# Second attention phase with exchanged sides of the weighing; third phase with its scales taken off GpSimd

**Profile.** The page is one execution under the profiler, slowest core; times in us unless marked ns, Lnnn a source line. Parts: engine busy times, 40 slices in busy tenths (PEclk is TensorE's granted clock), DMA queues, the critical chain, the costliest instruction groups (busy, mean ns, idle before and its releaser), DMA issues. The chain is left out here.

```text
span 1762.3 us, 48545 instructions
## 1 busy us (share of the span) xinstructions
PE 1399.1 (79%) x17186; PEld 1176.7 (67%) x17186; DVE 1065.4 (60%) x3173; ACT 764.5 (43%) x2096; POOL 616.7 (35%) x853
## 2 busy tenths in 40 slices
PE   5899388799999999999489973534992999995570
PEld 4787378677778777887369843534991777774560
DVE  4788442256666666657537666752555999984322
ACT  2556154344343433343026515422442888883230
POOL 1465400312222432422430067572007456435006
PEclk9999599899999999999699995666996999996895
DMA  9930111210000100000013335211322211110123
GB/s 337 377 112 15 40 45 43 76 62 15 16 11 15 33 21 10 29 14 8 16 59 101 88 72 176 59 53 55 96 80 56 86 39 46 33 27 25 56 63 95
DMA packets 126074, 117.19 MB, mean 67 GB/s; under 512 B 23824, under 2 KB 114832, under 8 KB 124560
## 3 DMA queue, kind: packets, MB, share of 16 engines
q1 hardware_dynamic: 111104, 87.71, 15.8%
q0 software_dynamic: 12288, 25.19, 4.9%
q10 hardware_dynamic: 2448, 1.19, 0.3%
HBM read 67.61 MB, written 46.42 MB: 65 GB/s over the span
## 5 line engine op out<-in xcount | busy, mean ns | idle before, releaser
L247 POOL DMA_INDIRECT slots<-rows,dest x192 | 189.4, 986 | 79.3 <-issue 53.3
L1779 PE MATMUL l1a_t_ps<-l1a_ctx,s_l1a_w_k 128*128 128x128 f32 x1024 | 122.5, 279 | 0.0
L1779 PEld LDWEIGHTS l1a_t_ps<-l1a_ctx,s_l1a_w_k 128*128 128x128 f32 x1024 | 119.7, 196 | 1.6 <-issue 1.6
L1761 PE MATMUL l1a_vo_ps<-s_l1a_w_v,l1a_ctx 128*64 128x512 f32 x512 | 116.9, 598 | 0.0
L503 POOL DMA_INDIRECT l3a_y_back<-answers,back x64 | 64.2, 1004 | 135.7 <-DMA answers<-y_sb 119.7
L2684 ACT ACTIVATE l3a_probs<-l3a_s_ps,l3a_least 128x128 f32<-128x128 f32 x384 | 102.6, 408 | 1.9 <-DVE l3a_least L2757 1.9
L1988 DVE TENSOR_TENSOR l1a_o_sb<-l1a_vo_ps,l1a_inv 128x512 f32<-128x512 f32 x64 | 41.1, 684 | 90.1 <-PE l1a_vo_ps L1801 89.9
L2577 PEld LDWEIGHTS l3a_t_ps<-ident,l3a_probs 128*128 128x128 f32 x512 | 60.8, 149 | 36.2 <-issue 21.0
L2677 ACT ACTIVATE l3a_pt<-l3a_t_ps 128x512 f32<-128x512 f32 x128 | 71.3, 609 | 27.2 <-PE l3a_t_ps L2577 26.0
L2757 DVE TENSOR_REDUCE l3a_least<-l3a_s_ps 128x8 f32<-128x1024 f32 x64 | 74.7, 1210 | 9.0 <-PE l3a_s_ps L2590 8.9
L2577 PE MATMUL l3a_t_ps<-ident,l3a_probs 128*128 128x128 f32 x512 | 74.2, 290 | 6.2 <-DVE l3a_v_all L2773 5.3
(11 more groups left out here) (473 smaller groups left out, 3853.0 us busy)
## 6 DMA issues: line engine op xcount, KB each, us to landing
slots<-l0a_zeros SPq DMA_DIRECT2D x8, 2112.0 KB, 13.7
xs<-slots SPq DMA_DIRECT2D x220, 64.0 KB, 1.8
answers<-y_sb SPq DMA_DIRECT2D x52, 256.0 KB, 2.3
l0a_ctx<-in_ctx_t SPq DMA_DIRECT2D x32, 128.0 KB, 7.4
l1a_ctx<-in_ctx_t SPq DMA_DIRECT2D x32, 128.0 KB
l2d_ctx<-in_ctx_tok SPq DMA_DIRECT2D x8, 512.0 KB, 4.5
slots<-rows,dest POOLq DMA_INDIRECT x192, 2.2
l3a_v_all<-in_l3a_ctx_v SPq DMA_DIRECT2D x64, 36.0 KB
```

Source lines behind the costliest of these rows:

```text
L247: core.nc.gpsimd.indirect_dma_start(core.slots[:, :], bass.IndirectOffsetOnAxis(ap=core.dest[:, k, i:i + 1], axis=0), self.rows[:, b % ROW ...
L1761: mm = mmul(vo_ps[h * S:(h + 1) * S, b, :, :], ctx_sb[:, i % SLOTS, half, b * S:(b + 1) * S], io["w_v"][:, half, h * 512:(h + 1) * 512], s ...
L1779: mm = mmul(bank_of("keys", i, half)[:, c * P:(c + 1) * P], io["w_k"][:, part, col:col + P], ctx_sb[:, i % SLOTS, part, :], start=(part == ...
```

**Timings so far.**

- Time, median of 3 runs: 1765.02 us (1762.16 to 1765.84)
- The profiled execution: its own time, its span: 1764.12 us, 1762.3 us
- TensorE (PE), weight loads (PEld): 1399.1 us (79%), 1176.7 us (67%)
- VectorE (DVE), ScalarE (ACT), GpSimd (POOL): 1065.4 us (60%), 764.5 us (43%), 616.7 us (35%)

**Reference program.**

```python
def _L1_xattn_ref(x, context, Wq, Wkv, null_kv, Wout, ln_scale, ln_bias):   # 16 heads of 64
    q = _split_heads(jnp.einsum('bnd,df->bnf', x, Wq))
    k, v = jnp.split(jnp.einsum('bmc,cf->bmf', context, Wkv), 2, axis=-1)
    k, v = (_split_heads(k), _split_heads(v))
    k = jnp.concatenate((nk, k), axis=-2)          # nk, nv: one null key and value for all
    v = jnp.concatenate((nv, v), axis=-2)
    attn = jax.nn.softmax(jnp.einsum('bhid,bhjd->bhij', q * scale, k), axis=-1)
    out = jnp.einsum('bhij,bhjd->bhid', attn, v)
    out = jnp.einsum('bnf,fd->bnd', out.transpose(0, 2, 1, 3).reshape(b, -1, INNER), Wout)
    return _layernorm(out) * ln_scale + ln_bias

def _L1_ffn_ref(x, Wg, W1, W2, W3, Ws1, Ws2, Ws3):     # 8 experts, the best 2 of each token
    top_logits, idx = jax.lax.top_k(xf @ Wg, 2)
    ...
    y = y + (silu(xf @ Ws1) * (xf @ Ws2)) @ Ws3        # the shared expert, for every token

def _L2_xattn_ref(embeds, patch_embeds, patch_lens, W_in, b_in, g_res, g_init):
    h = jnp.einsum('bld,ed->ble', rmsnorm(embeds, g_res), W_in) + b_in
    return _hnet_depool(h, rmsnorm(patch_embeds, g_init), patch_lens)
```

**Modification.** In the second attention the weighing has values as the weights that are loaded and turned probabilities as the moving side, so that its result is already head dimensions by tokens: `turn_o` and its two fills of the turning banks go, and ScalarE moves the result to `ot`, now of two buffers, adding the null value as a bias. With it goes the matmul that added the null value's row. VectorE divides the probabilities before they are turned (`scale_p`) and no longer the result (`scale_o`). In the depooling the scales of a row come by ScalarE's root and a reciprocal on VectorE, not by a power on GpSimd, and VectorE takes a gathered group in just ahead of its norm. In all three tiled attentions the routing's window of the last tile moves behind the tiles, and in the last two steps GpSimd sends no rows to slots. `front` is 4, not 3.

```diff
-    LAST_WINDOW = TILES + 4
+    FIRST_LATE, LAST_WINDOW = TILES - 1, TILES + 4
...
-            if i >= TILES:
+            if i >= self.FIRST_LATE:
...
     def after_pe(self, pe):
-        for i in range(TILES, self.LAST_WINDOW):
+        for i in range(self.FIRST_LATE, self.LAST_WINDOW):
...
-        for i in self.scatter_ready(j, most):
+        for i in self.scatter_ready(j, most if j < TILES - 2 else 0):
...
             def turn_p(j, half):
-                pe.wait_ge(done["exped"], at["exped"] + 2 * j + 2)
+                pe.wait_ge(done["p_scaled"], at["p_scaled"] + 2 * j + half + 1)
...
-                pe.wait_ge(done["o_ready"], at["o_ready"] + 2 * (i - 2) + b + 1)
+                pe.wait_ge(done["ot_ready"], at["ot_ready"] + 2 * (i - 2) + b + 1)
...
-            def turn_o(i, half):
-                pe.wait_ge(done["o_ready"], at["o_ready"] + 2 * i + 2)
-                bank_free("result", i, half)
-                for c in range(HALF):
-                    mm = nc.tensor.transpose(bank_of("result", i, half)[:, c * P:(c + 1) * P],
-                                             o_sb[:, half * HALF + c, :, :], core.ident[:, :])
-                mm.then_inc(done["filled"], 1)
...
             def weigh_v(j):
                 pe.wait_ge(*emptied("probs", j, 1))
                 pe.wait_ge(done["v_ready"], at["v_ready"] + 2 * min(j + 2, TILES))
-                pe.wait_ge(done["o_ready"], at["o_ready"] + 2 * j)
-                for c in range(PAIRS1):
-                    for h in range(2):
-                        rows = slice(h * S, (h + 1) * S)
-                        for b in range(2):
-                            cols = slice(b * S, (b + 1) * S)
-                            mm = mmul(vo_ps[cols, h, c, :], pt[rows, c, cols], v_sb[rows, j % 2, b, c, :],
-                                      start=True, stop=True)
+                pe.wait_ge(done["ot_ready"], at["ot_ready"] + 2 * j)
+                for m in range(HALF):
+                    for b in range(2):
+                        for c in (2 * m, 2 * m + 1):
+                            for h in range(2):
+                                rows, half = slice(h * S, (h + 1) * S), h ^ (c % 2)
+                                cols = slice(b * S, (b + 1) * S)
+                                to = slice(m * P + b * S, m * P + (b + 1) * S)
+                                mm = mmul(o_ps[half * S:(half + 1) * S, h, to], v_sb[rows, j % 2, b, c, :],
+                                          pt[rows, c, cols], start=True, stop=True)
                 mm.then_inc(done["pv_done"], 1)
 
             def final(i):
                 pe.wait_ge(done["add_step"], at["add_step"] + Y_STEPS * (i - 1) + 1)
-                dispatch.window_pe(pe, i)
+                if i < dispatch.FIRST_LATE:
+                    dispatch.window_pe(pe, i)
                 y = y_ps[:, 0:D]
-                mmul(y, core.top_row[:, :], row[:, :], start=True, stop=False)
-                for c in range(PAIRS1):
-                    if c % HALF == 0:
-                        pe.wait_ge(*emptied("result", i, c // HALF))
-                    mm = mmul(y, ot[:, c, :], io["w_o"][:, c, :], start=False, stop=(c == PAIRS1 - 1))
+                for h in range(2):
+                    pe.wait_ge(done["ot_ready"], at["ot_ready"] + 2 * i + h + 1)
+                    for m in range(HALF):
+                        mm = mmul(y, ot[:, i % 2, h, m, :], io["w_o"][:, h * HALF + m, :], start=(h + m == 0),
+                                  stop=(h * HALF + m == PAIRS1 - 1))
...
-            for c in range(PAIRS1):
-                mm = mmul(y_ps[0:1, 0:D], io["null_v"], io["w_o"][:, c, :], start=(c == 0), stop=(c == PAIRS1 - 1))
-            mm.then_inc(done["setup"], 1)
-            pe.wait_ge(done["cleared"], at["cleared"] + 1)
...
-            def ot_out(i, half):
-                act_eng.wait_ge(*filled("result", i, half))
-                act_eng.wait_ge(done["final"], at["final"] + i)
-                A.activation(ot[:, half_of(half), :], bank_of("result", i, half), ACT.Copy)\
-                    .then_inc(done["emptied"], 1)
+            def ot_out(i, h):
+                act_eng.wait_ge(done["pv_done"], at["pv_done"] + i + 1)
+                act_eng.wait_ge(done["final"], at["final"] + i - 1)
+                A.activation(ot[:, i % 2, h, :, :].rearrange("p m t -> p (m t)"), o_ps[:, h, :], ACT.Identity,
+                             bias=io["null_v"]).then_inc(done["ot_ready"], 1)
...
+                if tile(j - 1):
+                    ot_out(j - 1, 0)
+                    ot_out(j - 1, 1)
                 if tile(j):
                     pt_out(j, 0)
                     pt_out(j, 1)
...
                     exps(j + 1, 0)
                     exps(j + 1, 1)
                     null_exp(j + 1)
-                if tile(j - 1):
-                    ot_out(j - 1, 0)
-                    ot_out(j - 1, 1)
...
-            def scale_o(j):
-                dve.wait_ge(done["pv_done"], at["pv_done"] + j + 1)
-                dve.wait_ge(done["inv_ready"], at["inv_ready"] + j + 1)
-                dve.wait_ge(*filled("result", j - 1, 1))
-                for h in range(2):
-                    V.tensor_tensor(o_sb[:, :, h, :], vo_ps[:, h, :, :],
-                                    inv[:, j % 2, h, :].unsqueeze(2).broadcast_to([P, PAIRS1, HD1]), ALU.mult)\
-                        .then_inc(done["o_ready"], 1)
+                dve.wait_ge(done["p_scaled"], at["p_scaled"] + 2 * i)
+                V.reciprocal(inv[:, :, :], den[:, :, :]).then_inc(done["inv_ready"], 1)
+
+            def scale_p(i):
+                dve.wait_ge(done["inv_ready"], at["inv_ready"] + i + 1)
+                for half in range(2):
+                    part = probs[:, half_of(half), :, :]
+                    V.tensor_tensor(part, part, inv[:, :, half_of(half)].rearrange("p h c -> p c h").unsqueeze(3)
+                                    .broadcast_to([P, HALF, 2, S]), ALU.mult).then_inc(done["p_scaled"], 1)
...
+            def scale_roots(first, end):
+                part = slice(first * GT, end * GT)
+                act_eng.wait_ge(done["scale_var"], at["scale_var"] + scales_up_to(first))
+                A.activation(scale_var[:, part], scale_var[:, part], ACT.Sqrt).then_inc(done["scale_root"], 1)
...
+                if first_here <= g + 2 < GROUPS:
+                    scale_roots(g + 2, g + 3)
...
-            def scale_out(g):
-
-                part = slice(g * GT, (g + 1) * GT)
-                if g >= first_here:
-                    pool.wait_ge(done["arrived"], at["arrived"] + g - first_here + 1)
-                G.tensor_scalar(scale_var[:, part], core.mean_var[:, part, 1], 1.0 + RMS_EPS2, RMS_EPS2 * LN_EPS,
-                                ALU.mult, ALU.add).then_inc(done["scale_var"], 1)
-                pool.wait_ge(done["scale_var"], at["scale_var"] + g + 1)
-                G.tensor_tensor(scale_x[:, part], scale_var[:, part], core.minus_half[:, :], ALU.pow)\
-                    .then_inc(done["scale_x"], 1)
-
-            for g in range(first_here):
-                scale_out(g)
             for g in range(first_here, GROUPS):
                 gather(g)
-                if g > first_here:
-                    scale_out(g - 1)
-            scale_out(GROUPS - 1)
...
+                dve.wait_ge(done["arrived"], at["arrived"] + g - first_here + 1)
+                scale_var_of(g, g + 1)
+
+            def scale_var_of(first, end):
+
+                part = slice(first * GT, end * GT)
+                V.tensor_scalar(scale_var[:, part], core.mean_var[:, part, 1], 1.0 + RMS_EPS2, RMS_EPS2 * LN_EPS,
+                                ALU.mult, ALU.add).then_inc(done["scale_var"], 1)
+
+            def scale_of(first, end):
+                part = slice(first * GT, end * GT)
+                dve.wait_ge(done["scale_root"], at["scale_root"] + scales_up_to(first))
+                V.reciprocal(scale_x[:, part], scale_var[:, part]).then_inc(done["scale_x"], 1)
...
-            arrive(first_here)
             for g in range(GROUPS + 2):
                 if g + 1 < GROUPS:
                     patches(g + 1)
-                if first_here + g + 1 < GROUPS:
-                    arrive(first_here + g + 1)
                 if 1 <= g <= GROUPS:
                     update(g - 1)
                 if g >= 2:
                     dispatch.logits_out(dve, g - 2)
                 if 1 <= g <= GROUPS:
                     row_scale(g - 1)
+                if first_here <= g + 2 < GROUPS:
+                    arrive(g + 2)
                 if g - 2 in unit_ended_by:
                     dispatch.route(dve, unit_ended_by[g - 2])
+                if first_here <= g + 2 < GROUPS:
+                    scale_of(g + 2, g + 3)
...
-L1_FFN = Experts("l1f", 176, ACT.Silu, top=2, gated=True, shared=352, front=3, gathered_here=3)
+L1_FFN = Experts("l1f", 176, ACT.Silu, top=2, gated=True, shared=352, front=4, gathered_here=3)
...
```

(63 more changed lines are left out.)

**Predicted.** The prediction took TensorE, busy 279.95 of 280 us in the second attention, as the bound. It summed 42 us there, 11 us in the depooling and 4 us for the shared expert to 57 us: 1708 us, range 1685 to 1733 us.

**Effect.** Faster: a run takes 1.4% less time than it did.

The changed kernel took 1739.60 us (median of 4 runs, 1733.31 to 1741.51) against 1763.59 us before: the ratio is 0.9864, with a 95% interval from 0.9843 to 0.9885. That is 24 us faster, where 57 us were forecast.

What follows compares the result with a forecast made beforehand.

Steps and rivals of the forecast that it cites:

- the main mechanism: Second attention: TensorE sets the pace, so what leaves it leaves the end; 42 us counted.
- The rival fear: Second attention: scaling and wait for ScalarE become the tile's longest chain, 1.8 us a tile, about 1766 us; slower 0.04.
- The first step that failed: Second attention: removed matmuls, 1.09 and 0.43 us a tile, give 48.7 us over 32 tiles, counted as 42 us.
- The second step that failed: Depooling: shorter gathering without powers wins back about 11 of 18.8 us that VectorE and GpSimd wait.
- The rival explanation: Depooling, an experiment's rival: ScalarE's root, table and waits make steps long; early taking in stays within 4 us of 1740.
- The third step that failed: Tiled attentions: the moved last windows and held scatters were taken as nothing.
- The term for the shared expert: A further group, 5.3 us of TensorE, moves into a stretch where TensorE is busy 12.32 of 30 us; 4 us counted.

Runs made afterwards that it cites:

- the exchange as the only change: Kernel before with only the second attention's new weighing (values as weights, turned probabilities moving); depooling, front, last windows and sends as before: 1731.63 us, ratio 0.9818.

**Why the prediction was wrong in its size.**

The direction and the main mechanism held. The prediction was that in the second attention TensorE is the limit and that what leaves it leaves the end, 42 us; that the depooling would win 11 us and a further group of the shared expert in front of the experts 4 us; and that the moved last windows and the held sends count for nothing: 57 us in all, 1708 us. Measured were 24 us, 1739.60 us, a ratio of 0.9864 (0.9843 to 0.9885). By the traces the 33 us that are missing are 10.1 us of the 42, 3.0 us of the windows and sends, and 21.9 us of the depooling, which lost 10.9 us; the shared expert and the experts brought 2.0 us more than the 4 us up to the end of the shared tail.

**The main cause of the gain is the shorter turn of the second attention's pipeline.** TensorE was busy for 279.95 of 280 us before and 280.00 of 280 us after, at full clock, and a tile's turn, the time from one tile's scores to the next tile's, went from 15.81 to 14.76 us (the mean of the 29 turns from the third on; the first two kept their length). Between the scores of the first tile and of the last that is 482.2 us before and 451.5 us after. With the exchange as the only change the kernel took 1731.63 us, 0.9818 of the time before (0.9787 to 0.9849). The rival fear, that scaling the probabilities ahead of their turning would make the chain of a tile the limit, did not come true: VectorE rose from 181.81 to 197.25 us in 280 us, and TensorE was busy throughout.

**The first step that failed was the price of the removed matmuls.** It summed the busy time of two groups, the turning back of the result with 1.09 us a tile and the null value's row with 0.43 us, over 32 tiles, and took a little off for overlap: 42 us. With the exchange alone the phase's routing ended 31.6 us earlier and its first expert started 31.9 us earlier. The starts in the timeline have the price. The kernel before:

```profile
608.75 1.09 PE L1769 MATMUL l1a_t_ps<-ident,l1a_o_sb 128*128 128x128 f32 x8
...
609.57 3.65 PEld L1779 LDWEIGHTS l1a_t_ps<-l1a_ctx,s_l1a_w_k 128*128 128x128 f32 x32
609.68 3.74 PE L1779 MATMUL l1a_t_ps<-l1a_ctx,s_l1a_w_k 128*128 128x128 f32 x32
...
613.25 1.95 PE L1788 MATMUL l1a_t_ps<-l1a_xt,s_l1a_w_q 128*128 128x128 f32 x16
```

```profile
600.75 0.47 PE L1809 MATMUL l1a_y_ps<-l1a_row,top_row 128*128 128x128 f32 x2
...
601.06 1.95 PE L1813 MATMUL l1a_y_ps<-s_l1a_w_o,l1a_ot 128*128 128x128 f32 x16
```

The changed kernel:

```profile
604.35 3.65 PEld L1775 LDWEIGHTS l1a_t_ps<-l1a_ctx,s_l1a_w_k 128*128 128x128 f32 x32 [0.81 <-issue]
604.35 3.84 PE L1775 MATMUL l1a_t_ps<-l1a_ctx,s_l1a_w_k 128*128 128x128 f32 x32
...
608.02 1.95 PE L1784 MATMUL l1a_t_ps<-l1a_xt,s_l1a_w_q 128*128 128x128 f32 x16
```

From its start to the start of what follows, the turning back took 609.68 - 608.75 = 0.93 us and the null row's matmul 601.06 - 600.75 = 0.31 us: 1.24 us, not 1.52. The key projection behind the removed group then took 608.02 - 604.35 = 3.67 us, 0.10 us more than the 3.57 us before, and in this kind of turn, in which the router's matmuls come ahead, the output matmuls took 1.87 us where they took 1.79. 1.24 - 0.10 - 0.08 = 1.06 us, and 1.05 us were measured. In the other kind, in which TensorE turns rows for the router ahead, the null row's matmul took 0.22 us and the output matmuls 1.79 us in both kernels: 0.93 + 0.22 - 0.10 = 1.05 us. The weight loads show what the key projection lost. Before, its first load starts 0.11 us ahead of its first matmul (609.57 and 609.68 us), beside the turning; in the changed kernel both start at 604.35 us, and between 500 and 700 us its loads now stand idle where the turning's loads stood idle before.

```profile
L1775 PEld LDWEIGHTS l1a_t_ps<-l1a_ctx,s_l1a_w_k 128*128 128x128 f32 x448 | 51.1, 192 | 11.4 <-issue 11.4
```

The weight loads of the two removed groups, between 500 and 700 us before, would have been the nearer rows to sum:

```profile
L1769 PEld LDWEIGHTS l1a_t_ps<-ident,l1a_o_sb 128*128 128x128 f32 x96 | 10.3, 141 | 9.7 <-issue 9.7
...
L1809 PEld LDWEIGHTS l1a_y_ps<-l1a_row,top_row 128*128 128x128 f32 x26 | 3.9, 192 | 0.0
```

They give 10.3 / 12 + 3.9 / 13 = 1.16 us a tile, 37 us. The Trainium skill, "Perfetto Trace Analysis", section "Identifying the Most-Contended Engine", says that the busy share of matmuls is not a good measure of how close a kernel is to roofline, because TensorE's instructions are pipelined, and names the busy share of weight loads as one of two to use instead. That is a rule for a kernel's headroom; for the price of a group this trace points the same way, 1.16 us by weight loads and 1.52 us by matmuls where 1.05 us was measured.

**The second step that failed was the depooling, 11 us of gain forecast and 10.9 us lost; it was the largest miss.** The forecast took VectorE's 9.1 us of waiting for gathers and GpSimd's 9.7 us of waiting for destinations as time that shorter gathering would win back. The gathering did become shorter, 50.2 us from the first gather to the end of the last instead of 56.6 us, and VectorE idles 0.2 us for gathers where it waited 9.1 us. But the gathered group is now taken in on the chain that sets a step, between the update, in which VectorE adds a group's result to its tokens, and the norm, for which TensorE waits, and over the first five steps a step takes 15.34 us instead of 11.33 us. The sends to slots then wait 33.3 us for destinations, where they waited 9.7 us. With the depooling's part as the only change the kernel took 1766.39 us, no gain (1.0013, 0.9996 to 1.0030). With the groups taken in at the step's beginning again and all else changed, the kernel took 1730.50 us, 9.1 us less by the medians and 8.7 us less by the trace: that much is the place of the taking in.

The 11 us did not come even so. In that kernel VectorE idles 0.2 us for gathers too, and from the end of the shared tail to the last send the depooling took 162.8 us, against 159.1 us before; without the wait for gathers the depooling was no shorter. The rival explanation, ScalarE's root and its waits, holds a part there: in three of its five steps VectorE waits 1.81 us for the root. How much of the 3.7 us that is stays open. TensorE's granted clock has a small part in the longer step of the changed kernel: it was 0.60 on average between the first and the sixth update, 0.67 before, and the mixing took 3.62 us a step instead of 3.36 us, 0.26 of the 4.0 us.

**The third step that failed was to count the moved windows and the held sends as nothing.** Holding GpSimd's sends back in the last two steps left 28 of them behind the second attention, where 20 stood; they go out one by one, 0.96 us and 0.3 us of issue each, and the first expert started 7.8 us behind the end of the last. So a routing that ended 38.8 us earlier started its experts 28.9 us earlier. With the sends put back in that phase alone the kernel took 1728.72 us (0.9795, 0.9765 to 0.9825), 10.9 us less by the medians and 7.4 us less by the trace. The moved last window went the other way and was worth 4.1 us at the routing's end, so the two together came to 3.0 us at the first expert.

The term for the shared expert came near, in part by luck: with only three groups in front the last send of the depooling comes 2.5 us later, and 4 us had been counted. The room for the group was read from 850 to 880 us, where TensorE is busy for 12.32 of 30 us, but the groups in front run behind the routing's end, from 876.6 us. The stretch of the kernel before that has them, with columns of length, TensorE, weight loads, VectorE, ScalarE, GpSimd, granted clock, DMA share and GB/s:

```profile
880.00:910.00 30.00, 23.44 (x105) 14.27 (x103) 8.42 (x13) 5.37 (x9) 17.08 (x18) 0.96 0.16 51
```

In the changed kernel the held sends made more room. With the sends put back TensorE goes from the fourth group straight to the first expert, which then starts 10.3 us behind the end of the last send and not 7.8 us.

With both undone, groups taken in at the step's beginning and rows sent in the last two steps of the second attention, the kernel took 1724.80 us (0.9784, 0.9745 to 0.9824). In the traces that is 14.3 us at the last send, where the two alone sum up to 16.1 us; what the other 2 us are stays open. So does the worth of the moved last window outside the second attention, which in the first layer is as small as the few us by which executions of the same code differ there.

**What to carry to other kernels.**

On an engine that runs without a gap, price a group of instructions from its start to the start of what follows, not by its busy time, and ask what wait the group took over from the one behind it. A wait that disappears from a row is no gain by itself: look at what sets the length of a step with the wait gone, and put work that comes in from outside beside the stretch in which the other engine is busy. When a phase ends in a queue of equal transfers, holding some of them back moves them to the end one by one, each at its full time.

**What the runs showed of the hardware.**

A group of short matmuls can pay for a part of itself: it takes the wait for weights that the group behind it would have. Without the 8 turning matmuls ahead of them the same 32 records of the key projection took 3.67 us instead of 3.57 us, and their first weight load started with the first matmul and not 0.11 us ahead of it. One indirect send or gather of 128 rows held GpSimd for 0.96 us with 0.3 us of issue between, and 28 sends in a row took 35.2 us.
